# Computing the decay mixing with two VectorE scans instead of split-f16 matmuls

## The diff under test

The triangular matrix, its f16 split, the split and the transposing DMA of the normed rows ahead of the mixing, the mixing matmuls and their evacuation are gone. In their place VectorE runs two recurrences over the 4 x 256 numbers of each partition, `v[j] = d1*v[j-1] + xn[j]` and `u[j] = d0*u[j-1] + w0[j]*xn[j]`, in fp32 and one instruction each; the coefficient at the head of each row is zero. GpSimd computes `w0*xn` ahead of the second scan and `w1*v` behind the first; VectorE adds the two results and adds the sum to `xs`. The coefficient tile is built by GpSimd at the setup in place of the powers and the matrix. Transposes are now counted by an index of their own.

```diff
+        mixu_ready = sem("mixu_ready")
+        mixu_summed = sem("mixu_summed")
         silu_ready = sem("silu_ready")
         ahi_ready = sem("ahi_ready")
         xn_ready = sem("xn_ready")
@@ -261,7 +254,6 @@
             load_w(2)
             sp.dma_start(rows[C_SUD, :], su_dp.rearrange("(r c) -> r c", c=P)).then_inc(rows_in, 16)
...
+                    sp.wait_ge(xhl_ready, X * 2 + h + 1)
                     sp.sem_inc(xhl_seen, 1)
...
             pool.wait_ge(consts, 3)
+            pool.memset(coef[:, :, :, :], 1.0).then_inc(coef_ready, 1)
             pool.wait_ge(dec_in, 16)
-            pool.tensor_scalar(pw[:, 0, :], dec_bc[:, :], 0.9, 1.0, ALU.max, ALU.min).then_inc(pow_chain, 1)
-            pool.memset(rp[:, :, 0:1], 1.0).then_inc(pow_chain, 1)
-            for k in range(8):
-                n = 1 << k
-                pool.wait_ge(pow_chain, 2 * k + 2)
-                pool.tensor_tensor(rp[:, :, n:2 * n], rp[:, :, 0:n],
-                                   pw[:, k, :].unsqueeze(2).to_broadcast([P, 2, n]), ALU.mult).then_inc(pow_chain, 1)
-                pool.tensor_tensor(pw[:, k + 1, :], pw[:, k, :], pw[:, k, :], ALU.mult).then_inc(pow_chain, 1)
-
-            pool.wait_ge(pow_chain, 18)
-            pool.wait_ge(ident_ready, 1)
-            pool.tensor_tensor(dg[:, :, :], rp[:, :, 0:P], ident[:, :].unsqueeze(1).to_broadcast([P, 2, P]),
-                               ALU.mult).then_inc(dg_ready, 1)
...
-            pool.wait_ge(mixk_ready, 1)
-            pool.tensor_scalar(mxa[:, 0:D], rp[:, 0, :], w0s[:, 0:1], None, ALU.mult).then_inc(mix_chain, 1)
...
-            pool.wait_ge(mix_chain, 9)
-            pool.tensor_tensor(wmix[:, LO, :], mxa[:, :], wmix[:, HI, :], ALU.subtract).then_inc(wmix_ready, 1)
+            pool.wait_ge(coef_ready, 1)
+            pool.wait_ge(clip_ready, 1)
+            for a in range(2):
+                pool.tensor_scalar(coef[:, a], coef[:, a], dclip[:, a:a + 1], None, ALU.mult).then_inc(coef_ready, 1)
+            pool.wait_ge(coef_ready, 3)
+            pool.memset(coef[:, :, :, 0:1], 0.0).then_inc(coef_ready, 1)
+            pool.wait_ge(mix_in, 2 * 16)
+            pool.tensor_scalar(w_mix[:, :, :], mix_bc[:, :, :], 1.0 / XS, None, ALU.mult).then_inc(w_mix_ready, 1)
+            pool.wait_ge(w_mix_ready, 1)
 
...
@@ -388,8 +360,15 @@
                     L = it * LNS + LN_FIRST[jj]
                     ln_scalars(L)
                     if mid == "mix":
-
+                        M = it * MIXS + (jj == 2)
                         pool.wait_ge(xn_ready, L * TT + TT)
+                        pool.tensor_tensor(mixp[:, :, :], xn[:, :, :],
+                                           w_mix[:, 0, :].unsqueeze(1).to_broadcast([P, TT, D]),
+                                           ALU.mult).then_inc(mixp_ready, 1)
+                        pool.wait_ge(mixv_ready, M + 1)
+                        pool.tensor_tensor(mixv[:, :, :], mixv[:, :, :],
+                                           w_mix[:, 1, :].unsqueeze(1).to_broadcast([P, TT, D]),
+                                           ALU.mult).then_inc(mixv_weighted, 1)
                         pool.tensor_tensor(xs[:, ms, :, :], xs[:, ms, :, :],
                                            bias[:, :].unsqueeze(1).to_broadcast([P, TT, D]),
                                            ALU.add).then_inc(bias_added, 1)
...
-            def mix(ms):
-                for t in range(TT):
-                    n = 0
-                    for kb in range(KB):
-                        dst = T[t // 2][:, (t % 2) * D + kb * P:(t % 2 + 1) * D]
-                        wc = slice(0, D) if kb == 0 else slice(D, D + P)
-                        for a, w in ((HI, HI), (HI, LO), (LO, HI)):
-                            mm = pe.matmul(dst, xT[:, ms, a, t, kb, :], wmix[:, w, wc],
-                                           start=(t % 2 == 0 and n == 0), stop=(n == 5), skip_group_check=True)
-                            n += 1
-                    if t % 2:
-                        mm.then_inc(mix_done, 1)
-
             with pe.Fori(0, NIT) as it:
                 for jj, (fs, mid) in enumerate(PLAN):
                     ms = 1 - fs
                     J = it * JOBS + jj
-                    L = it * LNS + LN_FIRST[jj]
-                    pe.wait_ge(xT_in, L * 32)
+                    pe.wait_ge(xT_in, J * 32 + 32)
                     for c in range(NC):
                         K = it * (JOBS * NC) + jj * NC + c
                         up_gate(K, c, fs)
-                        if mid == "mix" and c == 4:
-                            pe.wait_ge(xT_in, L * 32 + 32)
-                            if jj == 1:
-                                pe.wait_ge(wmix_ready, 1)
-                            mix(ms)
                         if jj == 0 and c == LAG:
                             pe.wait_ge(wdlo_ready, NC + 1)
                         if c >= LAG:
...
                             dve.wait_ge(x_ffn, J * TT + TT)
                             layer_stats(ms)
                             mean_var(L)
-                        if mid == "mix" and c == 1:
-                            split_hi(L)
+                        if mid == "mix" and c == 2:
+                            dve.wait_ge(xn_ready, L * TT + TT)
+                            if jj == 1:
+                                dve.wait_ge(coef_ready, 4)
+                            dve.tensor_tensor_scan(mixv[:, :, :].rearrange("p t d -> p (t d)"),
+                                                   coef[:, 1].rearrange("p t d -> p (t d)"),
+                                                   xn[:, :, :].rearrange("p t d -> p (t d)"),
+                                                   0.0, ALU.mult, ALU.add).then_inc(mixv_ready, 1)
+                        if mid == "mix" and c == 3:
+                            dve.wait_ge(mixp_ready, M + 1)
+                            dve.tensor_tensor_scan(mixu[:, :, :].rearrange("p t d -> p (t d)"),
+                                                   coef[:, 0].rearrange("p t d -> p (t d)"),
+                                                   mixp[:, :, :].rearrange("p t d -> p (t d)"),
+                                                   0.0, ALU.mult, ALU.add).then_inc(mixu_ready, 1)
+                        if mid == "mix" and c == 4:
+                            dve.wait_ge(mixu_ready, M + 1)
+                            dve.wait_ge(mixv_weighted, M + 1)
+                            dve.tensor_tensor(mixu[:, :, :], mixu[:, :, :], mixv[:, :, :], ALU.add)\
+                               .then_inc(mixu_summed, 1)
                         if c == 6:
-                            split_hi(LM)
+                            split_hi(LM, J + 1)
                         dve.wait_ge(up_done, K + 1)
                         dve.wait_ge(silu_ready, K + 1)
                         dve.scalar_tensor_tensor(a32[:, c % 2, :], U[c % 2][:, :], beta[:, c:c + 1], sil[:, c % 2, :],
                                                  ALU.mult, ALU.mult).then_inc(a32_ready, 1)
-                        if mid == "mix" and c == 1:
-                            split_lo(L)
                         if c == 6:
-                            split_lo(LM)
+                            split_lo(J + 1)
                         dve.wait_ge(ahi_ready, K + 1)
                         dve.scalar_tensor_tensor(act[:, c, LO, :], act[:, c, HI, :], -LO_UP, a32[:, c % 2, :],
                                                  ALU.mult, ALU.add).then_inc(alo_ready, 1)
                         if c == 4:
                             if mid == "mix":
                                 dve.wait_ge(bias_added, M + 1)
-                                for t in range(TT):
-                                    dve.wait_ge(mix_done, M * 2 + t // 2 + 1)
-                                    dve.scalar_tensor_tensor(xs[:, ms, t, :],
-                                                             T[t // 2][:, (t % 2) * D:(t % 2 + 1) * D], kmix[:, 0:1],
-                                                             xs[:, ms, t, :], ALU.mult, ALU.add).then_inc(x_mix, 1)
-                                dve.wait_ge(x_mix, M * TT + TT)
+                                dve.wait_ge(mixu_summed, M + 1)
+                                dve.tensor_tensor(xs[:, ms, :, :], xs[:, ms, :, :], mixu[:, :, :], ALU.add)\
+                                   .then_inc(x_mix, 1)
+                                dve.wait_ge(x_mix, M + 1)
```

More of the change, by code:

```diff
@@ L41 @@
 F16_TOP = 2.0 ** 15
-MIX_TOP = 2.0 ** 14
 LO_UP = 2.0 ** 11
@@ L61, in macaron_kernel @@
     MIXS = 2
+    XTS = 4
     WD_TOP = (INTER // 4) ** 0.5
@@ L91, in macaron_kernel @@
         wdn = sb("wdn", [P, NC, 3, D], F16)
-        wmix = sb("wmix", [P, 2, D + P], F16)
+        coef = sb("coef", [P, 2, TT, D])
+        w_mix = sb("w_mix", [P, 2, D])
+        mixp = sb("mixp", [P, TT, D])
+        mixu = sb("mixu", [P, TT, D])
+        mixv = sb("mixv", [P, TT, D])
         bias = sb("bias", [P, D])
```

(58 more changed lines are left out.)

## The program it belongs to

```python
def mixing(x, weight, bias, decay_value):      # x: (16, 256, 256)
    # Wr[i, j] = w0[i] * d0 ** (j - i),  Wc[i, j] = w1[j] * d1 ** (j - i),  for j >= i, else 0
    # d0, d1 = clip(decay_value, 0.9, 1.0)
    return einsum('bes,st->bet', x, Wr + Wc) + bias

def ffn(x, ...):
    x = fwht(x * SU_ug) / 64
    up   = x @ W_up.T   * (Wscale_ug[:1024] * 64)
    gate = x @ W_gate.T * (Wscale_ug[1024:] * 64)
    x = fwht(silu(gate) * up * SU_dp) / 64
    return x @ W_down.T * (Wscale_dp * 64)

x = x + 0.5 * ffn(layernorm(x))
x = x + mixing(layernorm(x))
x = x + 0.5 * ffn(layernorm(x))
```

## Baseline

| what | value |
| --- | --- |
| time, median of 3 runs (lowest to highest) | 579.24 us (578.42 to 580.83) |
| profiled execution, span | 576.2 us |
| PE busy | 544.0 us (94%) |
| DVE busy | 350.7 us (61%) |
| ACT busy | 237.8 us (41%) |
| POOL busy | 96.2 us (17%) |
| mean granted TensorE clock | 0.987 |
| L497 PE, mixing matmuls, x192 | 17.2 us busy |
| L819 DVE, evacuation of the mixing, x32 | 13.2 us busy (1.65 us for each of eight) |
| L805 DVE, product of a chunk, x128 | 95.6 us busy, mean 747 ns |
| L812 DVE, low part of a chunk, x128 | 89.0 us busy, mean 695 ns |
| L624 ACT, high part of a chunk, x128 | 80.6 us busy, mean 630 ns |
| L393 POOL, bias add, x8 | 22.9 us busy, mean 2863 ns |

### Its profile

The page is one execution under the profiler, slowest core; times in us unless marked ns, Lnnn a source line. Parts: engine busy times, 40 slices in busy tenths (PEclk is TensorE's granted clock), DMA queues, the critical chain, the costliest instruction groups (busy, mean ns, idle before and its releaser), DMA issues.

```text
span 576.2 us, 9187 instructions
## 1 busy us (share of the span) xinstructions
PE 544.0 (94%) x3337; PEld 327.7 (57%) x3337; DVE 350.7 (61%) x682; ACT 237.8 (41%) x404; POOL 96.2 (17%) x158
## 2 busy tenths in 40 slices
PE   3787999999998999999998999999998999999997
PEld 2343566666564656656555666656664565656664
DVE  5956567676464468666454567676544466666554
ACT  4835543344342433454352334444342345443333
POOL 4905131111010111131010111131010013131000
PEclk9888999999999999999999999999998999999999
DMA  7130011211112011211203011210304011120302
GB/s 241 52 74 1 15 34 27 38 38 38 73 37 78 1 36 38 38 38 36 74 15 99 1 36 38 38 36 19 92 1 111 1 38 38 20 36 19 108 3 74
DMA packets 59493, 26.33 MB, mean 46 GB/s; under 512 B 53534, under 2 KB 55868, under 8 KB 59452
## 3 DMA queue, kind: packets, MB, share of 16 engines
q1 hardware_dynamic: 59452, 25.72, 18.9%
HBM read 8.40 MB, written 4.19 MB: 22 GB/s over the span
## 4 chain that ended last, share of the span: by engine, by line
issue 72%; POOL 12%; PE 9%; DVE 4%; DMA 1%; SPq 1%; ACT 1%; POOLq 0%; DVEq 0%; ACTq 0%
POOL rstd L327 4%; POOL xs L393 3%; PE Dn L484 3%; PE U L473 3%; PE G L473 3%; POOL nmr L329 2%; DMA wn<-in_L_ffn_W_up_dram 1%; POOL nmean L323 1%; POOL ve L324 1%; DVE wug L674 1%; DVE bfl L666 1%; DVE rmax L655 0%; PE T L497 0%; ACT xn L530 0%; DVE rmax L657 0%
## 5 line engine op out<-in xcount | busy, mean ns | idle before, releaser
L473 PE MATMUL G<-xT,wug 128*128 128x512 f16 x768 | 187.6, 380 | 11.0 <-issue 6.7
L473 PE MATMUL U<-xT,wug 128*128 128x512 f16 x768 | 189.1, 383 | 0.0
L484 PE MATMUL Dn<-wdn,act 128*128 128x256 f16 x1536 | 183.5, 273 | 1.8 <-DVE act L812 1.8
L484 PEld LDWEIGHTS Dn<-wdn,act 128*128 128x128 f16 x1536 | 149.3, 98 | 40.1 <-DVE act L812 5.7
L624 ACT ACTIVATE act<-a 128x512 f16<-128x512 f32 x128 | 80.6, 630 | 172.1 <-DVE a L805 172.1
L621 ACT ACTIVATE sil<-G,sug 128x512 f32<-128x512 f32 x128 | 86.9, 679 | 119.5 <-PE G L473 117.7
L812 DVE SCALAR_TENSOR_TENSOR act<-act,a 128x512 f16<-128x512 f16 x128 | 89.0, 695 | 72.4 <-ACT act L624 72.4
L805 DVE SCALAR_TENSOR_TENSOR a<-U,beta,sil 128x512 f32<-128x512 f32 x128 | 95.6, 747 | 60.6 <-PE U L473 60.4
L473 PEld LDWEIGHTS U<-xT,wug 128*128 128x128 f16 x768 | 75.6, 99 | 92.8 <-issue 2.8
L473 PEld LDWEIGHTS G<-xT,wug 128*128 128x128 f16 x768 | 75.0, 98 | 83.0 <-issue 8.6
L323 POOL TENSOR_TENSOR nmean<-mv,mone 128x4 f32<-128x4 f32 x25 | 5.0, 199 | 421.0 <-DVE mv L685 421.0
(11 more groups left out here) (108 smaller groups left out, 136.8 us busy)
## 6 DMA issues: line engine op xcount, KB each, us to landing
xs<-in_L_attn_x_dram SPq DMA_DIRECT2D x9, 512.0 KB, 3.3
out_dram<-xs SPq DMA_DIRECT2D x16, 256.0 KB, 2.1
wn<-in_L_ffn_W_gate_dram SPq DMA_DIRECT2D x2, 512.0 KB, 6.9
wds<-in_L_ffn_W_down_dram SPq DMA_DIRECT2D x2, 512.0 KB, 7.1
xT<-xhl SPq DMA_TRANSPOSE x50, 3.1
wn<-in_L_ffn_W_up_dram SPq DMA_DIRECT2D x2, 256.0 KB, 2.8
wn<-in_L_ffn_W_up_dram SPq DMA_DIRECT2D x1, 512.0 KB, 8.5
mix_bc<-in_L_attn_weight_dram SPq DMA_DIRECT2D x1, 256.0 KB, 7.6
```

Source lines behind the costliest of these rows:

```text
L473: mm = pe.matmul(banks[c % 2][:, :], wug[:, kind, w, kb, c * P:(c + 1) * P], xT[:, fs, h, :, kb, :], start=(n == 0), stop=(n == 5))
L484: mm = pe.matmul(Dn[t // 2][:, (t % 2) * D:(t % 2 + 1) * D], act[:, c, a, t * P:(t + 1) * P], wdn[:, c, w, :], start=(c == 0 and t % 2 == ...
```

## A guess before measuring

The prediction took VectorE's in-order chain, delayed by GpSimd, to bound mixing jobs after the change: +7.2 us in each of eight, 58 us, less 1 us at the setup, makes 636 us; range 604 to 658 us, slower 0.92.

## Timing with the edit

New time over old: 1.073, so slower.

The changed kernel takes 622.88 us (median of 4 runs, 620.01 to 630.78) against 579.91 us (median of 4, one more than in the table above; 578.42 to 580.83): 1.073 times the time before, 95% interval 1.069 to 1.077. Executions more than 1.5% above the fastest of their kernel, as the one of 630.78 us here, count in the medians of this document and not in its ratios. The profiled execution has a span of 618.3 us against 576.2 us.

A forecast was written before the change was run, and what follows sets the result against it.

The forecast's parts named there:

- VectorE's queue becomes the limit: Mixing jobs: TensorE sets the pace before; after the change VectorE's in-order queue was expected not to keep up.
- A scan costs two passes, 2.4 us: VectorE's two new scans: one pass bounds each below at 1.2 us; taken as twice that, 2.4 us.
- VectorE gets 3.6 us more a job: VectorE per mixing job: two adds and two scans, 7.2 us on; cast, subtraction and four evacuations, 3.6 us off.
- GpSimd and VectorE shut each other out, 2.2 and 2.9 us a job: Second product delays chunk 2's low part 2.2 us, bias add the second scan 2.9 us; the subtraction's lost 1.5 us goes.
- The sum, +7.2 us a job: VectorE's chain per mixing job grows about 7.2 us from its own work and GpSimd blocking; 58 us over eight jobs.
- The setup: Kernel setup before the jobs: forecast to get 1 us shorter.
- From the statistics to the next job it is 12.2 us, with no slack: End of a mixing job: layer-norm statistics end 7.2 us later, and the 12.2 us after them cannot absorb it.
- The mixing matmuls hold 2.5 us a job, 20 us in all, if VectorE keeps up: TensorE in eight mixing jobs: 2.15 us of matmuls plus a short wait come off, 559 us at best; faster 0.05.

## Afterwards

### Why the prediction was right, and where its terms were off

The main cause of the 43 us: the change moves the mixing from TensorE, where it cost 1 us a job in effect, onto VectorE and GpSimd, and VectorE's in-order chain then sets when a mixing job ends. A mixing job grew from 33.60 to 39.79 us, eight times, +49.6 us; 7.3 us came off at the ends of the loop's iterations. The runs split the growth in steps. Each is a difference of a job's mean length:

| kernel | a mixing job | step |
| --- | --- | --- |
| before | 33.60 us | |
| before, mixing matmuls left out | 32.63 us | -0.97 us |
| changed, without GpSimd's three large operations, elementwise adds for the scans | 33.72 us | +1.09 us: four VectorE passes for the split and the evacuation; the bias add gone too |
| changed, without GpSimd's three large operations | 36.57 us | +2.84 us: the scans' rate |
| changed | 39.79 us | +3.23 us: contention with GpSimd |

The last two steps depend on their order. With elementwise adds for the scans in the changed kernel and GpSimd's operations kept, a job took 37.90 us: by that way contention is +4.18 us and the scans' rate +1.89 us. The 0.95 us between the two ways is TensorE's clock: only with GpSimd's operations and the scans both out did it stay at 1.00 through the last 24 down matmuls of every mixing job, and from the first of these to the next job it was then 3.37 us, against 4.3 to 4.4 us on average in the three other kernels.

- **VectorE's queue becomes the limit.** Right. TensorE waited 30.3 us for VectorE's low parts and 19.9 us for its products, against 1.8 us and none.
- **A scan costs two passes, 2.4 us.** Right: 2.28 us for 128x1024 numbers where an elementwise add of the same tiles takes 1.21 us. The Trainium skill ("DVE: opcode table, instruction layouts, handler registers and perf-mode slots", Datapath and trigger behaviour) has the built-in scan at half throughput, and the trace agrees: 1.87 times.
- **VectorE gets 3.6 us more a job.** By durations right, in its effect too small: two scans at 2.28 and two adds at 1.22 us on, 3.55 us off, 3.45 us. With GpSimd's large operations left out the last step of the statistics started 24.52 us after the job's start on average, against 21.48 us in the kernel before without its mixing matmuls, where GpSimd's bias add still held the subtraction up by 1.5 us. So VectorE's own work came to about 3.0 + 1.5 = 4.5 us, 1.1 us over the durations. At least 0.7 us of that can be argued from the traces, though no run isolated it: the old subtraction ran while ScalarE made the high part, a step in which VectorE now stands idle for 0.70 us, and the new passes stand ahead of the product.
- **GpSimd and VectorE shut each other out, 2.2 and 2.9 us a job.** The mechanism is right, the size was over. Beside GpSimd's second product (`w1*v`) chunk 2's low part lost 0.96 us, not 2.2: the product took 2.36 us, not 2.86 as the bias add, and most of it ran beside a VectorE operation that reads PSUM and ScalarE's step. Beside the bias add the second scan lost 2.15 us, not 2.9. With the bias add left out alone the scan took 2.28 us and the kernel 606.42 us; with both products out as well, 598.36 us. All of it is worth 3.23 us a job with the scans in place (4.18 us with adds for them), where the prediction had 5.1; from either the 1.5 us go off that the old subtraction had lost.
- **The sum, +7.2 us a job.** Measured: +6.2 us. That it came so near is in part luck, as two of its terms missed in opposite directions: VectorE's own work 4.5 us for 3.6, contention 3.2 us for 5.1. The setup got 0.4 us shorter, where 1 us was forecast.
- **From the statistics to the next job it is 12.2 us, with no slack.** Right as a number (12.1 us on average in the changed kernel), for another reason than before. Before, TensorE was busy all through it. Now it is 11.2 us in the two of eight jobs in which TensorE kept its clock, as with elementwise adds for the scans and GpSimd's three operations out (11.3 us), and 12.1 to 12.9 us in the six others: there TensorE sits idle for 3.84 or 3.85 us ahead of the last 24 down matmuls and comes back slow (the windows are below). The prediction had neither the slack of 1 us nor the clock that takes it up.
- **The mixing matmuls hold 2.5 us a job, 20 us in all, if VectorE keeps up.** Not to be had with the rest of the schedule as it is, though the forecast did not rest on it. With the 24 matmuls of a job left out of the kernel before and nothing in their place, a job got 0.97 us shorter, not 2.5: TensorE did set the pace, but VectorE's chain was only 1 us behind. That kernel took 562.91 us against 579.09 us, but only 7.7 us of this came from the mixing jobs; 8.9 us came from waits at iteration ends that were absent.
- **Left out of the sum:** in the profiled executions TensorE lost 2.3, 1.9 and 2.4 us of idle time at three iteration ends before and nothing after the change. With slower matmuls behind them and less 1.6 us by which jobs behind a mixing job grew, that is 7.3 us. The forecast of +7.2 us a job was 1.0 us over, 8 us in eight; with these 7.3 us that is 15 us, where 636 and 622.9 us lie 13 us apart.

### What to carry to other kernels

Before work is moved off the busiest engine, leave it out there with nothing in its place: here that showed 1 us a job to be won in the job itself, not the 2.5 us of its duration, because another engine's in-order queue was only 1 us behind; compare stage by stage, since the total can hold a gain from elsewhere. Price the new work stage by stage on the engine that takes it, at the rate of the very instruction (a scan took 1.87 times an add), and place GpSimd's large SBUF operations where VectorE reads PSUM or idles; one bias add behind another GpSimd operation cost 2 us of every mixing job.

### What the runs showed of the hardware

- **The engines exclude each other for whole instructions.** The same 2.15 us was added to an add of 1.21 us and to a scan of 2.28 us beside the bias add; an operation with one PSUM input ran beside a GpSimd product in 0.75 us, its usual time. The Trainium skill ("SBUF — State Buffer", SBUF: two separate sides) calls it an exclusive lock between a GpSimd operation and a VectorE one with two SBUF inputs, where the first to start blocks the other; these rows, in which GpSimd had started first, agree, and the scan falls under it. The other order is not isolated here: the bias add starts 0.60 us before a VectorE low part ends and takes 2.81 us, where GpSimd's products of that size take 2.36 us.
- **TensorE's clock can fall over one wait of a few us.** Windows of the changed kernel, the last 24 down matmuls of the mixing job and the first matmuls of the next, then the last 24 down matmuls of another mixing job: length, busy time of each engine, granted clock, DMA share, GB/s.

```profile
core 0: us, PE busy (x) PEld busy (x) DVE busy (x) ACT busy (x) POOL busy (x), PEclk, DMA share, GB/s
253.20:257.40 4.20, 4.11 (x23) 2.89 (x24) 1.94 (x5) 0.63 (x1) 0.00 (x0) 0.59 0.36 70
257.40:260.00 2.60, 2.60 (x16) 1.27 (x14) 2.50 (x7) 0.69 (x1) 0.00 (x0) 1.00 0.00 0
...
579.60:582.90 3.30, 2.72 (x24) 2.21 (x25) 1.68 (x3) 0.63 (x1) 0.00 (x0) 1.00 0.44 84
```

After 3.85 us idle the granted clock was 0.59 on average over 4.2 us, so most of it at the lower of the two levels, 1.2 of 2.4 GHz: the 24 matmuls took 4.46 us, where 36 of them took 4.09 us at 1.00 in a job without mixing. In the same kernel it was 0.50 to 0.61 after each of the six waits of 3.84 or 3.85 us, and 1.00 after those of 3.14 and 2.85 us (the last window above is behind the latter). The length of the wait alone does not decide: with GpSimd's three operations out and the scans kept it fell after a wait of 3.48 us in one job and stayed at 1.00 after 3.47 us in two others. It also stayed at 1.00 after the wait of 2.22 us behind the second scan and, with adds for the scans and GpSimd's operations out, after waits of 1.64 and 0.57 us.
- **Waits at iteration ends come and go.** Ahead of the first matmul of an iteration TensorE idled 2.3, 1.9 and 2.4 us before and not at all after the change, yet with the bias add left out there were two such waits (7.2 us), and with the products out as well two (7.6 us). The executions with them moved 24 or 34 packets on an instruction queue, those without them 6. That points to the loading of instructions; no run isolated it, and what decides whether it happens stays open. With the bias add left out, the execution with the two waits took 613.79 us and the three others 604.1 to 608.6 us, so such waits may also be part of the spread of 620.01 to 630.78 us between executions of the changed kernel, of which only the first was traced; that is not shown.
